# Results of a routed layer fetched by plain indirect reads and added by VectorE, in the last two stages of an attention and mixture-of-experts kernel

## The chip, the cores and the metric

The kernel runs on one core of one Trainium2 chip. The metric is the device time of one launch in microseconds (us). Four compute engines take part: TensorE (PE; its weight loads are listed apart as PEld), VectorE (DVE), ScalarE (ACT) and GpSimd (POOL). SyncE (SP) issues most of the plain DMAs, POOL all the indirect ones. Each engine runs its own instructions strictly in the order in which they are written, and waits on semaphores that other engines and DMAs raise.

## The reference, cut to what matters

Four sequences (B = 4) of T = 2048 tokens with D = 256 columns go through one layer:

```
x = layernorm(x + attention(x))        # 16 heads, causal
x = layernorm(x + moe(x) + shared(x))  # 32 experts, 6 of them per token
moe(x)[t] = sum over the 6 chosen experts e of  weight[t, e] * down_e(relu(up_e x[t])^2)
```

The change touches only the sum over the six experts and the layernorm that follows it. Everything is float32 at the surface.

## The kernel before, in words

Tokens lie in 16 tiles of 128 (NT = 16), in four blocks of four tiles (TPC = 4, NC = 4). For each sequence b the kernel runs `project`, `attend`, `route` and `shared`. `shared` leaves x + shared(x) in DRAM (`acc_dram`) and, for each token, the six places (`slot`) in a list of 128 x 128 rows that is sorted by expert. The token rows are then sent to those places (`x_slots`, 96 indirect DMAs of 128 rows: SENDS = 16 tiles x 6), `routed(b)` runs the experts over the sorted rows in 32 groups of 512 (GROUPS = 32) and stores the weighted results in `y_slots`, and a third part fetches for each token its six rows of `y_slots` and adds them to the accumulator `acc` in SBUF. After that comes the layernorm (`Norm`: `normalise` on DVE, `roots` on ACT, `store` on SP), whose DVE part waits block by block for the sums.

The parts are laid over one another across sequences: sends and adds of earlier sequences lie on POOL inside `attend` of later ones. The order of the stages is: (project, attend, route, shared) for b = 0; the same for b = 1, then routed(0); for b = 2, then routed(1); for b = 3, then routed(2), routed(3) and last. Between stages stands a barrier of all engines. Inside the last two stages nothing else is left to cover the adds:

- routed(3) carries the 96 adds of sequence 2 (`adds`, `final` = 2). routed(2) carries instead the 96 sends of sequence 3. routed(0) and routed(1) carry neither.
- `last` carries the 96 adds of sequence 3 and its layernorm, and nothing else.

An add before the change is one indirect DMA with `compute_op=ALU.add` (L1316 in routed, L1454 in last): it reads 128 rows of 1 KB from `y_slots` and adds them to one tile of `acc` on the way. `adding(n)` gives the order: within a block of four tiles, k (which of the six experts) is the outer loop and the tile t the inner one, so four adds in a row go to four tiles, and add n waits for the landing of add n-4 on the same tile. There is no use of DVE for it.

In `routed` each engine runs a loop over steps s = 0 to 32. What matters of their orders is this:

- DVE, step s: copy the transposed rows of group s (L1361, xt), then relu of group s-1 out of PSUM (L1367, r), then four times `weights` for group s+1 (L1348, a 128x1024 float16 copy of one expert's weights, and L1351, a column). Then step s+1. After the loop, `normalise`.
- POOL, step s: wait for r of group s, h = r*r of group s (L1326), then the low part of h of group s-1 (L1332, hl), then its share of the 96 indirect DMAs: `range(96*s//33, 96*(s+1)//33)`, that is three in 30 of the steps and two in three of them (s = 0, 11, 22). After the loop, `norm.constants`.
- ACT, step s: the other half of xt (L1284), hh of group s-1 (L1290), the four results ys of group s-3 (L1298). PE: transposes of group s+1, z of group s (L1260), o of group s-2 (L1272). SP: the load of group g of `x_slots`, then the store of group g-4 to `y_slots`.

`x_row` holds the rows to be sent. In routed(3) all sends are done, and it isn't used.

Of the kernel before, what the change touches and what calls it, by code (L numbers as in the profile page):

```python
# [7 lines left out]
B, T, D = 4, 2048, 256  # L8
# [5 lines left out]
NGR, EPG, TOPG, TOPK = 8, 4, 4, 6  # L14
EPS = 1e-5
P = 128
# [3 lines left out]
TPC = CH // P  # L20
# [21 lines left out]
SENDS = NT * TOPK  # L42
# [2 lines left out]
PIECES = NX // PIECE  # L45
SPLITS = 6 * PIECES

FIRST, LIMIT, RATE, CARRY = 8, 96, 1.35, 800
VALUES = "values"
ORDER = ((0, 0.35), (VALUES, 0.6), (1, 1.0))  # L50
# [2 lines left out]
def layer(nc, x, xt, wqkv, bqkv, wo, bo, gate, ebias, up, down, rope_cos, rope_sin,  # L53
# [11 lines left out]
    with ctx:  # L65
# [17 lines left out]


        s_sent, *s_added = sems(ctx, "sent", *(f"added{n}" for n in range(TPC)))
        s_ld0, s_ld1, s_st0, s_st1 = sems(ctx, "w_in0", "w_in1", "w_out0", "w_out1")

        qkv_w = sb("qkv_w", [P, C, 2, QKV], f16)
# [94 lines left out]
        for b in range(B):  # L183
            qkv_ctx = ExitStack()
            with qkv_ctx:
                qs = sb("qs", [P, (NH // 2) * T], f16, qkv_ctx)
                ks = sb("ks", [P, NG * T], f16, qkv_ctx)
                vs = sb("vs", [P, NG, NT, 32], f32, qkv_ctx)
                project(nc, sb, pb, sems, retire, b, xt, xhl, qkv_w, bqkv, rope_cos, rope_sin, id16, qs, ks, vs)
                attend(nc, sb, pb, sems, retire, b, qs, ks, vs, attn, id32, id16, idb, fut,  # L190
                       up, down, w_dram, x_row, slot, x_slots, y_slots, acc, acc_dram,
                       s_sent, s_added, [s_ld0, s_ld1], [s_st0, s_st1])
            w_ctx = ExitStack()
            with w_ctx:
                w_all = sb("w_all", [P, NX, WROW], f16, w_ctx)
                ffn_ctx = ExitStack()
                with ffn_ctx:
                    x1 = sb("x1", [P, NT * D], f32, ffn_ctx)
                    x1t = sb("x1t", [P, 2, C, T], f16, ffn_ctx)
                    score = sb("score", [P, NT, NE], f32, ffn_ctx)  # L200
                    route(nc, sb, pb, sems, retire, b, x, w_dram, w_all, attn, wo_w, b_o, gate_w, id32, id16, x1, x1t, x_hl, score)
                    shared(nc, sb, pb, sems, retire, b, w_all, b_e, ones, earlier, upto, below, number, full,
                           x1, x1t, x_row, score, slot[b % 2], tile_e[b % 2], acc_dram[b % 2])
                if b:
                    routed(nc, sb, pb, sems, retire, b - 1, w_all, attn, x_row, slot, tile_e[(b - 1) % 2], x_slots, y_slots,
                           acc, acc_dram, id16, out, s_sent, s_added)
                if b == B - 1:
                    routed(nc, sb, pb, sems, retire, b, w_all, attn, x_row, slot, tile_e[b % 2], x_slots, y_slots,
                           acc, acc_dram, id16, out, s_sent, s_added)
        last(nc, sb, pb, sems, retire, slot, y_slots, acc, acc_dram, out, s_added)  # L210


def w_v(ap, width):
# [959 lines left out]
        retire(S)  # L1173


def routed(nc, sb, pb, sems, retire, b, w_all, attn, x_row, slot, tile_e, x_slots, y_slots, acc, acc_dram, id16, out, s_sent, s_added):

# [10 lines left out]
    with ph:  # L1188
# [15 lines left out]
        s_acc, = sems(ph, "e_acc")  # L1204
# [5 lines left out]
        with ph2:  # L1210
# [92 lines left out]
            @block.gpsimd  # L1303
            def _(pool):
                def send(n):
                    i, k = divmod(n, TOPK)
                    nc.gpsimd.indirect_dma_start(x_slots[(b + 1) % 2], bass.IndirectOffsetOnAxis(slot[(b + 1) % 2][:, i, k:k + 1], 0),
                                                 x_row[:, i, :], None).then_inc(s_sent, 16)

                def add(n):  # L1310
                    i, k, t = adding(n)
                    if n == 0:
                        pool.wait_ge(s_acc, 16)
                    if n >= TPC:
                        pool.wait_ge(s_added[t], 16 * (final * SENDS // TPC + n // TPC))
                    nc.gpsimd.indirect_dma_start(acc[:, i * D:(i + 1) * D], None, y_slots[final % 2],  # L1316
                                                 bass.IndirectOffsetOnAxis(slot[final % 2][:, i, k:k + 1], 0),
                                                 compute_op=ALU.add).then_inc(s_added[t], 16)

                for s in range(GROUPS + 1):  # L1320
                    if s < GROUPS:
                        pool.wait_ge(s_r, s + 1)
                        if s >= NB:
                            pool.wait_ge(s_lo, s - NB + 1)
                            pool.wait_ge(s_hi, s - NB + 1)
                        nc.gpsimd.tensor_tensor(h[s % NB][:, :], r[s % NB][:, :], r[s % NB][:, :], ALU.mult).then_inc(s_h, 1)  # L1326
                    if s >= 1:
                        d = s - 1
                        pool.wait_ge(s_hi, d + 1)
                        if d >= NB:  # L1330
                            pool.wait_ge(s_dn, d - NB + 1)
                        nc.gpsimd.tensor_tensor(hl[d % NB][:, :], h[d % NB][:, :], hh[d % NB][:, :], ALU.subtract).then_inc(s_lo, 1)  # L1332
                    for n in range(SENDS * s // (GROUPS + 1), SENDS * (s + 1) // (GROUPS + 1)):
                        if sends:
                            send(n)
                        if adds:
                            add(n)
                if sends:
                    pool.wait_ge(s_sent, 16 * SENDS * (b + 2))
                norm.constants()  # L1340

            @block.vector
            def _(dve):
                def weights(n):
# [5 lines left out]
                    dve.wait_ge(s_x[g % NXG], 16 * (g // NXG + 1))  # L1350
                    nc.vector.tensor_copy(wc[:, n:n + 1], xg[:, g % NXG, t, bass.ds(e + D, 1)]).then_inc(s_wc, 1)  # L1351

                for n in range(TPC):
                    weights(n)
                for s in range(GROUPS + 1):
                    if s < GROUPS:
                        g = s
                        dve.wait_ge(s_tr, g + 1)
                        if g >= 2:
                            dve.wait_ge(s_z, g - 1)  # L1360
                        nc.vector.tensor_copy(xt_[g % 2][:, 0:2, :], px[0][:, :].rearrange("p (q t) -> p q t", t=CH)).then_inc(s_xd, 1)  # L1361
                    if s >= 1:
                        d = s - 1
                        dve.wait_ge(s_z, d + 1)
                        if d >= NB:
                            dve.wait_ge(s_h, d - NB + 1)
                        nc.vector.tensor_scalar(r[d % NB][:, :], z[d % 2][:, :], 0.0, H_SCALE ** 0.5 / W_UP, ALU.max, ALU.mult).then_inc(s_r, 1)  # L1367
                    for n in range((s + 1) * TPC, min(s + 2, GROUPS) * TPC):
                        weights(n)
                if final is not None:  # L1370
                    norm.normalise(dve, s_added if adds else None)
        retire(S + [s_acc] + norm.S)


class Norm:
# [25 lines left out]
    def normalise(self, dve, s_added):  # L1401
        V = self.nc.vector
        for n in range(NC + 1):
            if n < NC:
                if s_added is not None:
                    for t in range(TPC):
                        dve.wait_ge(s_added[t], 16 * (self.b * SENDS // TPC + TOPK * (n + 1)))  # L1407
# [18 lines left out]
        sp.wait_ge(self.s_out, 16 * NC)  # L1426


def last(nc, sb, pb, sems, retire, slot, y_slots, acc, acc_dram, out, s_added):


    b = B - 1
    ph = ExitStack()
    with ph:
        s_acc, = sems(ph, "l_acc")
        norm = Norm(nc, sb, sems, ph, "ln", acc, out, b)
        ph2 = ExitStack()
        with ph2:  # L1438
# [19 lines left out]
            @block.scalar  # L1458
            def _(act):
# [1 line left out]

            @block.vector
            def _(dve):
                norm.normalise(dve, s_added)
        retire([s_acc] + norm.S)


# [54 lines left out]
```

## Time and profile before

| | us |
|---|---|
| median of 3 runs (lowest, highest) | 3803.45 (3794.78, 3804.7) |
| the profiled execution: its time | 3803.54 |
| its span, first to last instruction | 3801.3 |
| busy in it: PE, DVE, ACT, POOL | 2735.9, 2447.5, 1841.2, 1958.5 |
| routed(3), from its first instruction at 3317.02 to the first of last at 3604.88 | 287.9 |
| last, from 3604.88 to the end of the span | 196.4 |
| mean granted TensorE clock, 1 being full speed | 0.828 |

"Busy" counts the time in which an engine runs an instruction; waiting, branches and the issue of DMAs by SP are not in it. The span is cut into stages by the barriers. The median over runs and the profiled execution agree within 0.1 us. The profile names a time at which an instruction starts, counted from the start of the span, and how long it takes; in square brackets stands how long its engine had been idle before it and what ended that.

### The profile page before, as it was taken

Reading aid. Unit: us, or ns where it says so; the run is one execution under the profiler, and the core shown is the slowest. Engines: PE = TensorE matmul, PEld = TensorE weight load, DVE = VectorE, ACT = ScalarE, POOL = GpSimd, SP = SyncE. Lnnn points to the kernel's source line nnn. Section 1 sums busy time; section 2 is a strip of 40 time slices with the busy share of each in tenths; the row PEclk is TensorE's granted clock in tenths of the full one; section 3 lists DMA queues with packets and bytes.
Section 4 is the critical chain, followed back from the end, with each engine's and each line's share of the span. In section 5 each row is a group of like instructions: output and inputs, shape, how many; then the busy total and the mean of one; then the engine's idle time right before and its main releaser. Section 6 shows DMA issues by size and latency. Waiting matters only on the chain. (4 is left out here: it accounts for less than half of the span.)

```text
span 3801.3 us, 66525 instructions
## 1 busy us (share of the span) xinstructions
PE 2735.9 (72%) x23052; PEld 1378.4 (36%) x23052; DVE 2447.5 (64%) x5727; ACT 1841.2 (48%) x2933; POOL 1958.5 (52%) x1911
## 2 busy tenths in 40 slices
PE   5999977799996766699986766589997756456400
PEld 3222334322233555322232555322232455355300
DVE  7889845889875454889882555778883555464400
ACT  4467663457774344457664344446666334333200
POOL 5234355422335433444677433434578556588687
PEclk8689898679998888779997888768898878788755
DMA  2232342000103355111345155211244356677745
GB/s 78 95 120 107 134 188 87 12 34 28 42 30 140 101 164 158 35 54 68 62 59 158 56 166 159 94 45 62 60 59 59 125 185 205 214 173 189 184 69 86
DMA packets 251198, 393.62 MB, mean 104 GB/s; under 512 B 20976, under 2 KB 219888, under 8 KB 247792
## 3 DMA queue, kind: packets, MB, share of 16 engines
q1 hardware_dynamic: 173488, 263.50, 20.9%
q0 software_dynamic: 77376, 125.88, 14.8%
q8 instruction: 184, 3.01, 0.3%
q14 instruction: 150, 1.23, 0.1%
HBM read 201.08 MB, written 187.70 MB: 102 GB/s over the span
## 5 line engine op out<-in xcount | busy, mean ns | idle before, releaser
L777 DVE TENSOR_REDUCE mxp<-mx 128x1 f32<-128x512 f32 (+3 forms) x2560 | 1392.2, 603 | 239.1 <-PE mx L578 115.3
L680 ACT ACTIVATE pt<-sc 128x1024 f32<-128x1024 f32 (+3 forms) x1280 | 1096.4, 894 | 649.4 <-PE sc L600 643.8
L574 PE MATMUL mx<-ks,qs 48*128 48x512 f16 (+3 forms) x2560 | 844.8, 394 | 86.2 <-DVE mxp L777 55.6
L615 PE MATMUL pv<-pt,vs 128*32 128x512 f32 (+3 forms) x5120 | 664.3, 594 | 58.2 <-POOL pt L750 56.1
L600 PE MATMUL sc<-qs,ks 50*128 50x512 f16 (+3 forms) x2560 | 633.0, 376 | 47.2 <-ACT pt L680 29.8
L750 POOL TENSOR_SCALAR_AFFINE_SELECT pt<-pt 128x512 f32<-128x512 f32 x256 | 196.8, 770 | 902.3 <-ACT pt L680 901.2
L574 PEld LDWEIGHTS mx<-ks,qs 48*128 48x128 f16 x2560 | 210.3, 96 | 811.5 <-DVE mxp L777 722.0
L1348 DVE COPY wt<-w_all 128x1024 f16 x512 | 311.8, 611 | 223.1 <-issue 175.8
L1241 PE MATMUL px<-id,attn 128*128 128x128 f16 x2048 | 181.5, 259 | 363.8 <-DMA attn<-x_slots 346.9
L1326 POOL TENSOR_TENSOR h<-r 128x512 f32<-128x512 f32 x128 | 152.1, 1188 | 420.9 <-DVE r L1367 387.2
L736 POOL DMA_INDIRECT acc<-y_slots,slot x192 | 298.8, 1556 | 48.1 <-issue 46.3
L727 POOL DMA_INDIRECT x_slots<-x_row,slot x288 | 278.9, 968 | 73.6 <-issue 73.6
L1241 PEld LDWEIGHTS px<-id,attn 128*128 128x128 f16 x2048 | 156.0, 118 | 393.6 <-DMA attn<-x_slots 373.8
L1290 ACT ACTIVATE hh<-h 128x512 f16<-128x512 f32 x128 | 80.6, 630 | 425.9 <-POOL h L1326 419.1
L578 PE MATMUL mx<-fut,idb 64*128 64x128 bf16 (+1 forms) x2048 | 271.6, 226 | 0.0
L1260 PE MATMUL z<-xt,wt 128*128 128x128 f16 x3072 | 250.2, 253 | 1.2 <-DVE xt L1361 1.1
L600 PEld LDWEIGHTS sc<-qs,ks 50*128 50x128 f16 x2560 | 176.9, 97 | 187.0 <-ACT pt L680 110.0
L1260 PEld LDWEIGHTS z<-xt,wt 128*128 128x128 f16 x3072 | 234.8, 117 | 2.0 <-DVE xt L1361 2.0
L578 PEld LDWEIGHTS mx<-fut,idb 64*128 64x128 bf16 x2048 | 195.8, 107 | 82.4 <-issue 38.5
L1284 ACT ACTIVATE xt<-px 128x1024 f16<-128x1024 f16 x128 | 131.7, 1029 | 180.8 <-PE px L1241 180.6
L1272 PE MATMUL o<-wt,hh 128*128 128x256 f16 x1024 | 191.3, 289 | 35.6 <-POOL hl L1332 35.4
L1298 ACT ACTIVATE ys<-o,wc 128x256 f32<-128x256 f32 x512 | 198.7, 470 | 13.1 <-PE o L1272 13.1
(164 smaller groups left out, 3823.7 us busy)
## 6 DMA issues: line engine op xcount, KB each, us to landing
attn<-x_slots SPq DMA_DIRECT2D x128, 576.0 KB, 5.5
y_slots<-ys SPq DMA_DIRECT2D x128, 512.0 KB, 3.5
x_slots<-empty SPq DMA_DIRECT2D x64, 576.0 KB, 4.9
w_all<-w_dram SPq DMA_DIRECT2D x16, 2304.0 KB, 19.9
w_dram<-w_out POOLq DMA_DIRECT2D x12, 768.0 KB, 4.0
xs<-xt SPq DMA_DIRECT2D x16, 512.0 KB, 4.3
xin<-x SPq DMA_DIRECT2D x16, 512.0 KB, 6.1
acc_dram<-x SPq DMA_DIRECT2D x4, 2048.0 KB, 6.3
```

The source lines that it names most:

```text
L574: mm = nc.tensor.matmul(mx[at % NMX][:, 0:w], qs[lo:lo + M_ROW, q0:q0 + P], ks[lo:lo + M_ROW, kcol(c) + c0:kcol(c) + c0 + w], start=True, ...
L578: mm = nc.tensor.matmul(mx[at % NMX][:, w - P + half * HALF:w], idb[lo:lo + HALF, half, :], fut[lo:lo + HALF, half, half * HALF:P], start= ...
L600: mm = nc.tensor.matmul(sc[at % NSC][:, par, 0:CH - r], ks[lo:lo + M_ROW + 2, kcol(c) + j * P:kcol(c) + (j + 1) * P], qs[lo:lo + M_ROW + 2 ...
L615: mm = nc.tensor.matmul(pv[32 * h:32 * h + 32, r:CH], vs[:, QGR[c], j, :], pt[k % NP][:, h, r:CH], start=(j == 0), stop=(k in ends), tile_ ...
L680: nc.scalar.activation(pt[k % NP][:, 2 * pair:2 * pair + 2, r:CH], sc[at % NSC][:, :, 0:CH - r], ACT.Exp, scale=DH ** -0.5).then_inc(s_ex, 1)
L727: nc.gpsimd.indirect_dma_start(x_slots[(b - 1) % 2], bass.IndirectOffsetOnAxis(slot[(b - 1) % 2][:, i, k:k + 1], 0), xr[:, i, :], None).th ...
L736: nc.gpsimd.indirect_dma_start(acc[:, i * D:(i + 1) * D], None, y_slots[b % 2], bass.IndirectOffsetOnAxis(slot[b % 2][:, i, k:k + 1], 0), ...
L777: nc.vector.reduce_max(mxp[c % 2][:, piece, col:col + 1], mx[at % NMX][:, 0:w], AX.X).then_inc(s_red, 1)
L1241: mm = nc.tensor.transpose(px[q // 2][:, q % 2 * CH + t * P:q % 2 * CH + (t + 1) * P], xh_[:, g % NXG, t, q * P:(q + 1) * P], id16[:, :])
L1260: mm = nc.tensor.matmul(z[g % 2][:, t * P:(t + 1) * P], w[:, c, wh, :], xt_[g % 2][:, xh * C + c, t * P:(t + 1) * P], start=(k == 0), stop ...
L1298: nc.scalar.activation(ys[d % NYS][:, t, :], o[d % 2][t // 2][:, t % 2 * D:(t % 2 + 1) * D], ACT.Copy, scale=wc[:, d * TPC + t:d * TPC + t ...
L1348: nc.vector.tensor_copy(wt[n % NW][:, :], w_all[:, bass.ds(e, 1), :].rearrange("p o c -> p (o c)")).then_inc(s_wt, 1)
```

## The change: what it does

In routed(3) and last, the accumulating DMA becomes a plain indirect read into one of twelve buffers of 128x256 float32 (`yg`, NYG = 12), and DVE adds the buffer to `acc` with one `tensor_tensor` (`total`). In routed(3) the buffers lie in the unused `x_row`, in last in SBUF of their own. The adds in `attend` stay as they were.

The waits: read n waits, from n = 12 on, until add n-12 is done (`s_sum`). Add n waits for its read (`s_got`), from n = 4 on for add n-4, and the first of a stage for the load of `acc` from DRAM, for which POOL waited before. In routed(3), DVE does at the end of step s, behind `weights`, the adds whose reads POOL issued in its step s-1; after the loop the last three, and then the whole of `normalise`. In last, the 24 adds of a block stand in `normalise` ahead of the block's statistics.

```diff
@@ routed, POOL
                 def add(n):
                     i, k, t = adding(n)
-                    if n == 0:
-                        pool.wait_ge(s_acc, 16)
-                    if n >= TPC:
-                        pool.wait_ge(s_added[t], 16 * (final * SENDS // TPC + n // TPC))
-                    nc.gpsimd.indirect_dma_start(acc[:, i * D:(i + 1) * D], None, y_slots[final % 2],
-                                                 bass.IndirectOffsetOnAxis(slot[final % 2][:, i, k:k + 1], 0),
-                                                 compute_op=ALU.add).then_inc(s_added[t], 16)
+                    if n >= NYG:
+                        pool.wait_ge(s_sum, n - NYG + 1)
+                    nc.gpsimd.indirect_dma_start(yg[:, n % NYG, :], None, y_slots[final % 2],
+                                                 bass.IndirectOffsetOnAxis(slot[final % 2][:, i, k:k + 1], 0)).then_inc(s_got[n % NYG], 16)
@@ routed, DVE
+                def total(n):
+                    if n == 0:
+                        dve.wait_ge(s_acc, 16)
+                    dve.wait_ge(s_got[n % NYG], 16 * (n // NYG + 1))
+                    if n >= TPC:
+                        dve.wait_ge(s_sum, n - TPC + 1)
+                    at = adding(n)[0] * D
+                    nc.vector.tensor_tensor(acc[:, at:at + D], acc[:, at:at + D], yg[:, n % NYG, :], ALU.add).then_inc(s_sum, 1)
+
                 for n in range(TPC):
                     weights(n)
                 for s in range(GROUPS + 1):
...
                     for n in range((s + 1) * TPC, min(s + 2, GROUPS) * TPC):
                         weights(n)
+                    if adds and s:
+                        for n in range(SENDS * (s - 1) // (GROUPS + 1), SENDS * s // (GROUPS + 1)):
+                            total(n)
+                if adds:
+                    for n in range(SENDS * GROUPS // (GROUPS + 1), SENDS):
+                        total(n)
                 if final is not None:
-                    norm.normalise(dve, s_added if adds else None)
+                    norm.normalise(dve, s_sum if adds else None)
@@ Norm.normalise
+                if total is not None:
+                    for m in range(n * TPC * TOPK, (n + 1) * TPC * TOPK):
+                        total(m)
+                if s_sum is not None:
+                    dve.wait_ge(s_sum, (n + 1) * TPC * TOPK)
@@ last, POOL
                 norm.constants()
-                pool.wait_ge(s_acc, 16)
                 for n in range(SENDS):
                     i, k, t = adding(n)
-                    if n >= TPC:
-                        pool.wait_ge(s_added[t], 16 * (b * SENDS // TPC + n // TPC))
-                    nc.gpsimd.indirect_dma_start(acc[:, i * D:(i + 1) * D], None, y_slots[b % 2],
-                                                 bass.IndirectOffsetOnAxis(slot[b % 2][:, i, k:k + 1], 0),
-                                                 compute_op=ALU.add).then_inc(s_added[t], 16)
+                    if n >= NYG:
+                        pool.wait_ge(s_sum, n - NYG + 1)
+                    nc.gpsimd.indirect_dma_start(yg[:, n % NYG, :], None, y_slots[b % 2],
+                                                 bass.IndirectOffsetOnAxis(slot[b % 2][:, i, k:k + 1], 0)).then_inc(s_got[n % NYG], 16)
```

## Rows read from the trace of the kernel before

**Rows 1.** Chain that ended last, by line, and its last two links (start, us, what).

```profile
by line: POOL acc L1454 3.8%; issue 0.8%; DMA acc<-acc_dram 0.2%; DMA acc<-y_slots,slot 0.1%; DVE acc L1419 0.1%; POOLq L1438 0.0%; DVE n_st L1409 0.0%; DVEq L1438 0.0%; DVE n_mv L1412 0.0%; DVE n_rstd L1416 0.0%; DVEq L1407 0.0%
...
3786.75 1.85 POOLq L1438
3788.91 3.87 DMA acc<-y_slots,slot
```

**Rows 2.** Line 1454: durations in ns (min/median/max), first and last start, idle before.

```profile
L1454 POOL DMA_INDIRECT acc<-y_slots,slot x96: 1546/1547/1565, 3613.0 to 3788.9; - x96
  issue: 28.9, 95
  DMA acc<-acc_dram: 8.0, 1
```

**Rows 3.** Timeline of the start and the end of last: start, us, engine, line.

```profile
3604.88 0.10 POOL L1392 MEMSET n_eps<- 128x1 f32 x1 [13.56 <-POOLq L118]
...
3788.91 1.55 POOL L1454 DMA_INDIRECT acc<-y_slots,slot  x1 [0.30 <-issue]
3792.90 1.41 DVE L1409 BATCH_NORM_STATS2 n_st<-acc 128x6 f32<-128x256 f32 x4 [41.10 <-DMA acc<-y_slots,slot]
```

**Rows 4.** Line 1326 on POOL, in the windows of routed(1), routed(2) and routed(3).

```profile
L1326 POOL TENSOR_TENSOR h<-r x32: 1039/1096/1308, 2173.5 to 2376.7; 128x512 f32<-128x512 f32 x32
L1326 POOL TENSOR_TENSOR h<-r x32: 1035/1050/1299, 3067.2 to 3290.7; 128x512 f32<-128x512 f32 x32
L1326 POOL TENSOR_TENSOR h<-r x32: 1041/1624/1649, 3335.3 to 3576.5; 128x512 f32<-128x512 f32 x32
```

**Rows 5.** Groups by line, 3300 to 3640: busy us, mean ns, idle before.

```profile
L1316 POOL DMA_INDIRECT acc<-y_slots,slot x96 | 151.5, 1578 | 24.4 <-issue 23.2 <-POOL hl L1332 0.5
L1332 POOL TENSOR_TENSOR hl<-h,hh 128x512 f16<-128x512 f32 x32 | 50.4, 1574 | 0.0
L1326 POOL TENSOR_TENSOR h<-r 128x512 f32<-128x512 f32 x32 | 46.7, 1459 | 41.1 <-DVE r L1367 41.1
```

**Rows 6.** Timeline of POOL in routed(2): one step that waited for r.

```profile
3168.44 1.04 POOL L1326 TENSOR_TENSOR h<-r 128x512 f32<-128x512 f32 x1 [3.85 <-DVE r L1367]
3169.44 1.34 POOL L1332 TENSOR_TENSOR hl<-h,hh 128x512 f16<-128x512 f32 x1
3170.93 1.04 POOL L1307 DMA_INDIRECT x_slots<-x_row,slot  x1 [0.15 <-POOL hl L1332]
3172.28 0.98 POOL L1307 DMA_INDIRECT x_slots<-x_row,slot  x1 [0.30 <-issue]
3173.56 0.97 POOL L1307 DMA_INDIRECT x_slots<-x_row,slot  x1 [0.30 <-issue]
```

**Rows 7.** Timeline at the end of routed(2): the last send and its landing.

```profile
3300.53 0.97 POOL L1307 DMA_INDIRECT x_slots<-x_row,slot  x1 [0.30 <-issue]
3303.03 0.10 POOL L1392 MEMSET n_eps<- 128x1 f32 x1 [1.53 <-DMA x_slots<-x_row,slot]
```

**Rows 8.** DMA issues in 3320 to 3600: median us from issue to landing, last.

```profile
attn<-x_slots SPq DMA_DIRECT2D x30, 576.0 KB, 6.0
y_slots<-ys SPq DMA_DIRECT2D x32, 512.0 KB, 3.5
```

**Rows 9.** Timeline in routed(3), DVE and POOL: relu, weights (first), next step.

```profile
3334.54 0.69 DVE L1367 TENSOR_SCALAR r<-z 128x512 f32<-128x512 f32 x1 [0.25 <-PE z L1260]
3335.29 0.43 DVE L1348 COPY wt<-w_all 128x1024 f16 x1
3335.32 1.29 POOL L1326 TENSOR_TENSOR h<-r 128x512 f32<-128x512 f32 x1 [32.19 <-DVE r L1367]
...
3338.34 0.68 DVE L1361 COPY xt<-px 128x1024 f16<-128x1024 f16 x1
...
3338.94 0.68 DVE L1367 TENSOR_SCALAR r<-z 128x512 f32<-128x512 f32 x1
```

**Rows 10.** DVE groups of two-input operations, whole span: busy us, mean ns, idle.

```profile
L410 DVE TENSOR_TENSOR rot<-rc,rs 128x320 f32<-128x320 f32 x64 | 57.3, 896 | 0.0
L396 DVE TENSOR_TENSOR qkv<-pj,b_qkv 128x384 f32<-128x384 f32 x64 | 34.8, 543 | 12.0 <-PE pj L293 12.0
L1129 DVE TENSOR_TENSOR pmax<-bsc 128x256 f32<-128x256 f32 x4 | 1.7, 425 | 0.1
```

**Rows 11.** Timeline at the end of routed(3): DVE's statistics and scaling.

```profile
3593.19 1.39 DVE L1409 BATCH_NORM_STATS2 n_st<-acc 128x6 f32<-128x256 f32 x4
3594.51 0.36 DVE L1412 BATCH_NORM_AGGREGATE n_mv<-n_st 128x2 f32<-128x6 f32 x4
3599.34 0.17 DVE L1416 RECIPROCAL n_rstd<-n_sd 128x4 f32<-128x4 f32 x1
3599.54 1.38 DVE L1419 TENSOR_SCALAR acc<-acc,n_mv,n_rstd 128x256 f32<-128x256 f32 x4
```

More of the change, by code:

```diff
@@ L46 @@
 SPLITS = 6 * PIECES
+NYG = 12
 FIRST, LIMIT, RATE, CARRY = 8, 96, 1.35, 800
@@ L85, in layer @@
         s_sent, *s_added = sems(ctx, "sent", *(f"added{n}" for n in range(TPC)))
+        s_got = sems(ctx, *(f"got{n}" for n in range(NYG)))
         s_ld0, s_ld1, s_st0, s_st1 = sems(ctx, "w_in0", "w_in1", "w_out0", "w_out1")
@@ L205, in layer @@
                     routed(nc, sb, pb, sems, retire, b - 1, w_all, attn, x_row, slot, tile_e[(b - 1) % 2], x_slots, y_slots,
-                           acc, acc_dram, id16, out, s_sent, s_added)
+                           acc, acc_dram, id16, out, s_sent, s_got)
                 if b == B - 1:
                     routed(nc, sb, pb, sems, retire, b, w_all, attn, x_row, slot, tile_e[b % 2], x_slots, y_slots,
-                           acc, acc_dram, id16, out, s_sent, s_added)
-        last(nc, sb, pb, sems, retire, slot, y_slots, acc, acc_dram, out, s_added)
+                           acc, acc_dram, id16, out, s_sent, s_got)
+        last(nc, sb, pb, sems, retire, slot, y_slots, acc, acc_dram, out, s_got)
 def w_v(ap, width):
@@ L1173, in shared, with routed @@
         retire(S)
-def routed(nc, sb, pb, sems, retire, b, w_all, attn, x_row, slot, tile_e, x_slots, y_slots, acc, acc_dram, id16, out, s_sent, s_added):
+def routed(nc, sb, pb, sems, retire, b, w_all, attn, x_row, slot, tile_e, x_slots, y_slots, acc, acc_dram, id16, out, s_sent, s_got):
     f32, f16 = mybir.dt.float32, mybir.dt.float16
@@ L1203, in routed @@
         s_x, s_y = [s_x0, s_x1, s_x2], [s_y0, s_y1, s_y2]
-        s_acc, = sems(ph, "e_acc")
+        s_acc, s_sum = sems(ph, "e_acc", "e_sum")
+        yg = x_row[:, :, :].rearrange("p i c -> p (i c)")[:, 0:NYG * D].rearrange("p (n d) -> p n d", d=D)
         xg = attn[:, 0:NXG * TPC * XROW].rearrange("p (n t c) -> p n t c", n=NXG, t=TPC)
@@ L1369, in _ @@
                         weights(n)
+                    if adds and s:
[4 more added lines that the diff above has]
+                        total(n)
                 if final is not None:
-                    norm.normalise(dve, s_added if adds else None)
-        retire(S + [s_acc] + norm.S)
+                    norm.normalise(dve, s_sum if adds else None)
+        retire(S + [s_acc, s_sum] + norm.S)
 class Norm:
@@ L1399, in roots, with normalise @@
                                       mybir.ActivationFunctionType.Sqrt, bias=self.eps[:, :]).then_inc(self.s_sd, 1)
-    def normalise(self, dve, s_added):
+    def normalise(self, dve, s_sum, total=None):
         V = self.nc.vector
@@ L1404, in normalise @@
             if n < NC:
-                if s_added is not None:
-                    for t in range(TPC):
-                        dve.wait_ge(s_added[t], 16 * (self.b * SENDS // TPC + TOPK * (n + 1)))
+                if total is not None:
[3 more added lines that the diff above has]
+                    dve.wait_ge(s_sum, (n + 1) * TPC * TOPK)
                 for i in range(n * TPC, (n + 1) * TPC):
@@ L1426, in store, with last @@
         sp.wait_ge(self.s_out, 16 * NC)
-def last(nc, sb, pb, sems, retire, slot, y_slots, acc, acc_dram, out, s_added):
+def last(nc, sb, pb, sems, retire, slot, y_slots, acc, acc_dram, out, s_got):
     b = B - 1
@@ L1434, in last @@
     with ph:
-        s_acc, = sems(ph, "l_acc")
+        s_acc, s_sum = sems(ph, "l_acc", "l_sum")
+        yg = sb("yg", [P, NYG, D], mybir.dt.float32, ph)
         norm = Norm(nc, sb, sems, ph, "ln", acc, out, b)
@@ L1463, in _, with total @@
             def _(dve):
-                norm.normalise(dve, s_added)
-        retire([s_acc] + norm.S)
+                def total(n):
+                    if n == 0:
+                        dve.wait_ge(s_acc, 16)
+                    dve.wait_ge(s_got[n % NYG], 16 * (SENDS // NYG + n // NYG + 1))
+                    if n >= TPC:
+                        dve.wait_ge(s_sum, n - TPC + 1)
+                    at = adding(n)[0] * D
+                    nc.vector.tensor_tensor(acc[:, at:at + D], acc[:, at:at + D], yg[:, n % NYG, :], ALU.add).then_inc(s_sum, 1)
+                norm.normalise(dve, s_sum, total)
+        retire([s_acc, s_sum] + norm.S)
 def kernel(**inputs):
```

## The prediction, written before the changed kernel was run

> **What bounds the kernel now.** I read the chain of waits first, since it says which work the end hangs on: its named last part is line 1454 on POOL, 3.8% of the span, and then one landing of 3.87 us [rows 1]. So last is bound by POOL making the adds. The row of that line gives 96 pieces of 1.547 us, 28.9 us of issue between them in 95 gaps (0.30 each), and 8.0 us before the first, spent on the load of acc [rows 2]. Their pitch is (3788.91 - 3612.99)/95 = 1.85 us. The landing stands at both ends: the last add's instruction ends at 3788.91 + 1.55 = 3790.46, its data have landed at 3788.91 + 3.87 = 3792.78 (2.32 us later), and the statistics start at 3792.90, 0.12 us after that [rows 1, 3].
>
> In routed(3) I look at the pace of line 1326, h, one per group: (3576.5 - 3335.3)/31 = 7.78 us, against 6.55 in routed(1), where POOL has no indirect DMA, and 7.21 in routed(2) with the sends [rows 4]. POOL's work per group is 1.46 + 1.57 + 96/33 x (1.578 + 0.30) = 8.5 us by the rows, a little above the pace, as the spans of h and hl overlap by some 0.6 [rows 5]. So POOL sets the pace of routed(3) too, by about 1.2 us a group over routed(1).
>
> **Price of a plain read.** No row shows a plain indirect read. The nearest is the send, an indirect write of rows of 1152 bytes without addition: 0.97 to 1.04 us, 0.30 between [rows 6]. The other end is the accumulating read, 1.55 [rows 2]. Below the send there is no reason to go: the number of rows is the same, 128. I take 0.98 and a pitch of 1.28; it is near the send, because the addition is what goes away. The landing behind the instruction is 3303.03 - 3301.50 = 1.53 us for a send with nothing beside it [rows 7] and 2.32 for an accumulating read, also alone. In routed(3) it lies beside loads that take 6.0 and stores that take 3.5 us for four times its bytes [rows 8]; 3.5 is the upper end. I take 2.3 in last, and 2.4 in routed(3): a plain read should need less than 2.32 alone, and the traffic gives that back.
>
> **Price of an add on DVE.** 128x256 float32 with two inputs in SBUF took 0.425 us [rows 10]; back to back, the instruction behind starts some 0.35 later (the pitch of xt to r is 0.60 for 0.68, so 0.08 overlaps [rows 9]).
>
> **last.** POOL no longer waits for acc: its first read starts at 3604.88 + 0.10 + 0.30 = 3605.3 [rows 3]. The 96th starts 95 x 1.28 = 121.6 later, ends at +0.98, lands at +2.3, is added after 0.12 + 0.35: statistics start at 3730.7 instead of 3792.90. Behind them nothing changes. Gain 62.2 us. Cover: DVE has 1.28 us per read and needs 0.35 and its waits. It starts 8 us late, for acc, with six reads landed or on the way, against twelve buffers, so POOL does not stop. If acc came later than 12 x 1.28 = 15 us, POOL would wait. The statistics and scaling of a block (1.4 + 0.4 + 0.2 + 1.4 = 3.4 us) hold DVE up by under three reads.
>
> **routed(3).** POOL's own share falls to about 2.4 (h and hl) + 2.9 x 1.28 = 6.1 us a group; if that were all, the pace would fall to that of routed(2). But the place of the adds makes a new wait. In step s DVE makes r of group s-1, then weights, then the adds whose reads POOL issues in its step s-1; and POOL begins that step only once r of group s-1 is there. So DVE asks for data whose fetch its own relu has just released. Behind the waiting add on DVE stand xt and r of the next step; PE waits for xt (z), POOL for r, ACT for h. The loop, in one step with three reads:
> - r ends, h starts: 3335.32 - 3335.23 = 0.09 [rows 9];
> - h, hl, three reads to the end of the third, from a step in which POOL had waited for r just so: 3174.53 - 3168.44 = 6.09 [rows 6];
> - landing 2.4; wait and start 0.12; add 0.35; xt 0.60; r 0.68 [rows 9].
>
> That is 7.93 + 2.4 = 10.33 us. Weights, 3335.29 to 3338.34, 3.05 us [rows 9], are hidden under POOL's 6.09. The two-group path over the load of x (issue of x, 6.0 us, transposes, weights, xt, r, h, ys) is some 14 us for two steps, under 20.7. Three of the steps have two reads and save 1.28 each. From the first h to the last: 31 x 10.33 - 3.8 = 316.4 against 241.2 [rows 4], 75.2 us more.
>
> The tail: after the last h come 6.09, hl and its gap 1.49 and three more reads 3.60 [rows 6], 2.3 + 0.12 + 0.35: 13.95. Then all four blocks of the layernorm, which now stand behind all adds: 4 x (1.32 + 0.28) + 4 x (0.20 + 1.30) = 12.4 [rows 11]; before, two blocks' statistics were done early. 26.35 against 3600.92 - 3576.5 = 24.4: 2 us more.
>
> **Sum.** 3803.54 (the profiled execution's own time; the span is 3801.3) + 75.2 + 2.0 - 62.2 = 3818.5; the median of the runs, 3803.45, is 0.1 less, so I say 3818.
>
> One rule bears on this and speaks against the change. The rows show the cost of two inputs in SBUF: 320 columns took 896 ns beside POOL's multiplications, while 384 columns with one input in PSUM took 543 [rows 10]. The Trainium skill ("SBUF — State Buffer", section "Who interferes with whom") has a DVE instruction with two SBUF inputs contend with a GpSimd one that reads SBUF, the later one blocking in full. In routed(3) the adds would by this be free of h and hl, since the loop puts them behind the reads. Whether the making of descriptors, which reads the places in slot, counts as reading is what the fourth rival below prices.
>
> **Rivals.**
> 1. The landing is short, and the change wins. Place: the same loop. Each 0.1 us of landing is 3.2 us of the kernel over 32 waits. At 1.53 us, as a lone send has it, the step is 9.46, routed(3) gains 31 x 9.46 - 3.8 - 241.2 = 48.3 and 1.2 in the tail, last falls by 63: 3803.5 - 13.5 = 3790. The sign turns at 1.93 us; faster by over 0.3% (11.4 us, about what a measurement can tell from no change) needs less than 1.57. For it: 1.53 is measured. Against: that is a write with no load or store beside it; here 576 KB of x are under way in most of the step.
> 2. The loop does not close, as if the reads ran a step ahead: the pace becomes routed(2)'s 7.21 [rows 4], 31 x 7.21 = 223.5, a gain of 17.7 less 2 in the tail, with 62.2 in last: 3726. Against it stand the orders of DVE and POOL in the code; for it only that I may have misread them.
> 3. A plain read costs POOL what the accumulating one does. Pitch 1.85: the step is 12.05, routed(3) 31 x 12.05 - 5.6 - 241.2 = 126.8 longer and 5.4 in its tail; last gains only the 8.0 us of the load less 0.5: 3928. For it: both read 128 rows of 1 KB. Against: the send's 0.97 with as many rows.
> 4. Each add takes the port from POOL while it makes a descriptor, and puts off each read in last by its 0.35: 33.6 us, so 3852. Against it: sends ran beside DVE's weight copies in routed(2) at 0.97 to 1.04 us [rows 6], and the accumulating reads at 1.578 there against 1.547 alone [rows 2, 5], so such sharing cost 0.03.
>
> **How the numbers follow.** The forecast 0.68, with its own range 3793 to 3852 (landing 1.6 to 3.5 us); rival 1 0.15, rival 2 0.05, rival 3 0.05, rival 4 0.07. Of the forecast's share 0.26 lies under 3815 (landing below 2.3 us) and 0.42 above. Slower: 0.42 + 0.05 + 0.07 = 0.54; within 0.3%: 0.26; faster: 0.20. The range reaches from 3785, past rival 1's point, to 3852; below it lies rival 2 with a few in a hundred of rival 1, above it rival 3 and part of rival 4.
>
> **What would show it.** Last: indirect reads at a pitch of 1.28 us, statistics of the fourth block 62 us earlier in the stage. In routed(3): h every 10.3 us; DVE idle some 4 to 5 us a step ahead of its adds with the DMA from y_slots named; POOL idle ahead of each h for DVE's r, where it hardly idled before. The forecast is wrong if h comes at 7 us, if the plain read takes over 1.2 us, or if DVE waits for PE or x and not for the reads.

## The result and the profile after

| | before | after |
|---|---|---|
| median of the runs, us | 3799.89 (4 runs) | 3850.03 (4 runs, 3841.43 to 3856.18) |
| ratio, 95% interval | | 1.0131 [1.0105, 1.0156] |
| the profiled execution: time, span | 3803.54, 3801.3 | 3849.32, 3847.1 |
| start of routed(3) | 3317.0 | 3310.8 |
| routed(3), us | 287.9 | 403.9 |
| last, us | 196.4 | 132.5 |

The kernel became 1.3% slower. The two stages moved in opposite ways, by far more than the sum shows: 116.0 us lost in routed(3), 63.9 won in last. The 6.3 us by which routed(3) starts earlier lie in code that the change doesn't touch; they are variation between executions. 116.0 - 63.9 - 6.3 = 45.8 us is the difference of the spans.

**last.** The chain of waits of the changed kernel, by line, then line 1474 (indirect reads) with its idle time and who ended it:

```profile
by line: POOL yg L1474 2.0%; issue 0.7%; DMA yg<-y_slots,slot 0.3%; DVE acc L1439 0.1%; DVE n_st L1429 0.1%; DVE acc L1490 0.1%; POOLq L1459 0.0%; DVE n_mv L1432 0.0%; DVEq L1459 0.0%; DVE n_rstd L1436 0.0%; POOLq L122 0.0%; POOL n_eps L141
```

```profile
L1474 POOL DMA_INDIRECT yg<-y_slots,slot x96: 940/946/2019, 3715.3 to 3835.4; - x96
  issue: 28.3, 92
  DVE acc L1490: 1.2, 4
```

Where POOL's accumulating DMA held 3.8% of the span [rows 1], the plain read holds 2.0%. It costs 0.95 us instead of 1.55 [rows 2], at a pitch of (3835.4 - 3715.3)/95 = 1.26, and POOL waits for a buffer only four times, 1.2 us in all. The end of the stage on the timeline:

```profile
3835.35 0.95 POOL L1474 DMA_INDIRECT yg<-y_slots,slot  x1 [0.30 <-issue]
...
3838.16 0.42 DVE L1490 TENSOR_TENSOR acc<-acc,yg 128x256 f32<-128x256 f32 x1 [0.88 <-DMA yg<-y_slots,slot]
3838.62 1.41 DVE L1429 BATCH_NORM_STATS2 n_st<-acc 128x6 f32<-128x256 f32 x4
```

The last read ends at 3835.35 + 0.95 = 3836.30 and is added at 3838.16. With the 0.12 us from landing to the instruction that waits for it [rows 3], a read with nothing big beside it lands 3838.16 - 0.12 - 3836.30 = 1.74 us behind its instruction.

**routed(3).** The row of h (the square on POOL, one per group) in the stage gives the pace, (3685.6 - 3329.0)/31 = 11.50 us, against 7.78 in [rows 4]:

```profile
L1329 POOL TENSOR_TENSOR h<-r x32: 1038/1147/1287, 3329.0 to 3685.6; 128x512 f32<-128x512 f32 x32
```

(The line numbers of one and the same instruction shift by a few from kernel to kernel; in routed(3), `x_row` is the memory of the twelve buffers.) Who waited for whom there (us in all, times, longest), in 3320 to 3690:

```profile
ACT hh L1296 <- POOL h L1329: 270.5, 32, 9.9
POOL h L1329 <- DVE r L1379: 205.1, 32, 32.1
DVE acc L1363 <- DMA x_row<-y_slots,slot: 184.8, 71, 5.3
```

This is a ring: ScalarE waits for POOL, POOL for VectorE's relu, VectorE for reads that POOL issued. One turn of it on the timeline:

```profile
3654.65 1.15 POOL L1329 TENSOR_TENSOR h<-r 128x512 f32<-128x512 f32 x1 [5.19 <-DVE r L1379]
...
3654.89 1.20 DVE L1351 COPY wt<-w_all 128x1024 f16 x1
...
3656.07 1.31 DVE L1351 COPY wt<-w_all 128x1024 f16 x1
...
3657.25 0.98 POOL L1320 DMA_INDIRECT x_row<-y_slots,slot  x1 [0.15 <-POOL hl L1335]
...
3657.95 0.36 SPq L1232 DMA_DIRECT2D y_slots<-ys  x1
...
3658.40 0.46 SPq L1228 DMA_DIRECT2D attn<-x_slots  x1
3658.53 0.95 POOL L1320 DMA_INDIRECT x_row<-y_slots,slot  x1 [0.30 <-issue]
...
3659.79 0.95 POOL L1320 DMA_INDIRECT x_row<-y_slots,slot  x1 [0.30 <-issue]
3660.33 0.43 DVE L1363 TENSOR_TENSOR acc<-acc,x_row 128x256 f32<-128x256 f32 x1 [2.49 <-DMA x_row<-y_slots,slot]
3664.95 0.76 DVE L1363 TENSOR_TENSOR acc<-acc,x_row 128x256 f32<-128x256 f32 x2 [4.20 <-DMA x_row<-y_slots,slot]
3665.63 0.69 DVE L1373 COPY xt<-px 128x1024 f16<-128x1024 f16 x1
3666.23 0.68 DVE L1379 TENSOR_SCALAR r<-z 128x512 f32<-128x512 f32 x1
...
3666.99 1.15 POOL L1329 TENSOR_TENSOR h<-r 128x512 f32<-128x512 f32 x1 [6.26 <-DVE r L1379]
```

The first read, issued before SP's two big transfers, is added 2.1 us behind its instruction. The second and third come behind the store to y_slots (512 KB, 3657.95) and the load of x (576 KB, 3658.40), and both are there only at 3664.95, 4.2 us after POOL had ended the third. In this step the turn takes 12.3 us, 4.2 of them for the wait from the end of the third read to its add. It is one of the longer steps: from 3596 to 3667 six steps took 11.3 to 12.3 us, with 3.1 to 4.4 for that wait.

### The profile page after: what moved, and what is told of

Read it like the earlier page. It is cut to its first block and busy times, and to the rows that moved or that the text cites. A ratio compares the mean times of both kernels' runs of the same rounds, so it can differ in the third digit from the quotient of the medians.

```text
span 3847.1 us, 66887 instructions
## 1 busy us (share of the span) xinstructions
PE 2768.3 (72%) x23052; PEld 1414.1 (37%) x23052; DVE 2519.6 (65%) x5919; ACT 1839.3 (48%) x2933; POOL 1846.1 (48%) x1911
## 3 DMA queue, kind: packets, MB, share of 16 engines
q0 software_dynamic: 58944, 125.88, 12.3%
## 5 line engine op out<-in xcount | busy, mean ns | idle before, releaser
L1247 PE MATMUL px<-id,attn 128*128 128x128 f16 x2048 | 194.2, 270 | 440.9 <-DMA attn<-x_slots 287.2
L1351 DVE COPY wt<-w_all 128x1024 f16 x512 | 308.3, 606 | 178.5 <-issue 132.5
L1329 POOL TENSOR_TENSOR h<-r 128x512 f32<-128x512 f32 x128 | 142.5, 1113 | 582.0 <-DVE r L1379 577.9
L1247 PEld LDWEIGHTS px<-id,attn 128*128 128x128 f16 x2048 | 167.8, 123 | 469.7 <-DMA attn<-x_slots 308.3
L1266 PE MATMUL z<-xt,wt 128*128 128x128 f16 x3072 | 274.2, 267 | 5.2 <-DVE xt L1373 5.1
L1266 PEld LDWEIGHTS z<-xt,wt 128*128 128x128 f16 x3072 | 258.5, 125 | 6.4 <-DVE xt L1373 6.4
L1304 ACT ACTIVATE ys<-o,wc 128x256 f32<-128x256 f32 x512 | 198.7, 471 | 11.3 <-PE o L1278 11.3
```

Of the source, the lines that this page charges most:

```text
L1247: mm = nc.tensor.transpose(px[q // 2][:, q % 2 * CH + t * P:q % 2 * CH + (t + 1) * P], xh_[:, g % NXG, t, q * P:(q + 1) * P], id16[:, :])
L1266: mm = nc.tensor.matmul(z[g % 2][:, t * P:(t + 1) * P], w[:, c, wh, :], xt_[g % 2][:, xh * C + c, t * P:(t + 1) * P], start=(k == 0), stop ...
L1304: nc.scalar.activation(ys[d % NYS][:, t, :], o[d % 2][t // 2][:, t % 2 * D:(t % 2 + 1) * D], ACT.Copy, scale=wc[:, d * TPC + t:d * TPC + t ...
L1351: nc.vector.tensor_copy(wt[n % NW][:, :], w_all[:, bass.ds(e, 1), :].rearrange("p o c -> p (o c)")).then_inc(s_wt, 1)
```

## The experiments

The pace named below is always that of h in routed(3), from its first to its last start. "Against" names the median of the kernel before in the same series of runs.

**The change in last alone** (routed(3) adds by accumulating DMAs as before):

```diff
 # routed, POOL
-nc.gpsimd.indirect_dma_start(yg[:, n % NYG, :], None, ...).then_inc(s_got[n % NYG], 16)
+nc.gpsimd.indirect_dma_start(acc[:, i * D:(i + 1) * D], None, ..., compute_op=ALU.add).then_inc(s_added[t], 16)
 # routed, DVE: no total(n)
```

> The change in last alone; routed(3) adds by accumulating DMAs as before. Theory (the whole loss lies in routed(3), where each step waits for the reads that its own relu releases; last gains by itself): last takes 132 to 133 us against 196.4 before, routed(3) stays at 287 to 289 us, the kernel comes out 62 to 64 us below before, near 3738. Rival (last owes part of its length to what routed(3) leaves behind, or the loss is spread over both): last over 140 us or routed(3) over 300.

Measured: 3726.5 against 3792.55, ratio 0.9815 [0.9789, 0.9842], 66 us less. routed(3) ran from 3311.0 to 3596.3, 285.3 us, and last took 3728.9 - 3596.3 = 132.6. The two rows, h in routed(3) and the first instruction of last:

```profile
L1332 POOL TENSOR_TENSOR h<-r x32: 1041/1552/1639, 3328.7 to 3567.9; 128x512 f32<-128x512 f32 x32
...
3596.30 0.10 POOL L1398 MEMSET n_eps<- 128x1 f32 x1 [13.54 <-POOLq L122]
```

The gain of last stands by itself, and the whole loss belongs to routed(3). The kernel gained 2 us more than the 62 to 64 that I had expected, and routed(3) came out 2 us under my 287 to 289.

**Adds one step later.** With the edit below, LAG = 2; the changed kernel is LAG = 1.

```diff
-if adds and s:
-    for n in range(SENDS * (s - 1) // (GROUPS + 1), SENDS * s // (GROUPS + 1)):
+if adds and s >= LAG:
+    for n in range(SENDS * (s - LAG) // (GROUPS + 1), SENDS * (s - LAG + 1) // (GROUPS + 1)):
         total(n)
 # after the loop: the rest, from SENDS * (GROUPS + 1 - LAG) // (GROUPS + 1) on
```

> The changed kernel with one difference: in routed(3) DVE's step s adds the reads of POOL's step s-2 instead of s-1 (four rounds of buffers, all needed waits kept). Theory A (the step is a loop through the landing): the wait has a whole step more, the loop opens, h comes every 7.0 to 7.8 us instead of 11.5, routed(3) takes 265 to 290 us and the kernel 3715 to 3745. Rival B (the adds cost by what they are: 1.3 us of DVE per step, two inputs in SBUF, traffic of the reads): the number of adds and reads is the same, so h still comes every 10.5 us or more and the kernel stays over 3815.

Measured: 3731.15 against 3792.55, ratio 0.9838 [0.9821, 0.9856]; pace (3563.0 - 3324.2)/31 = 7.70 us; routed(3) 286.4. The rows of h and of the add with its wait, and behind them the add with its wait in the changed kernel, over the whole stage:

```profile
L1330 POOL TENSOR_TENSOR h<-r x32: 1038/1133/1290, 3324.2 to 3563.0; 128x512 f32<-128x512 f32 x32
...
L1364 DVE TENSOR_TENSOR acc<-acc,x_row x96: 406/415/2861, 3331.7 to 3575.4; 128x256 f32<-128x256 f32 x96
  DMA x_row<-y_slots,slot: 8.1, 6
```
```profile
L1363 DVE TENSOR_TENSOR acc<-acc,x_row x96: 417/425/1964, 3333.3 to 3698.0; 128x256 f32<-128x256 f32 x96
...
  DMA x_row<-y_slots,slot: 193.7, 76
```

The same 96 reads and adds, 8.1 us of waiting for reads instead of 193.7, and routed(3) is 117.5 us shorter than in the changed kernel (1.3% slower becomes 1.6% faster). The place of the adds in DVE's order made the loss, not what they cost. The second half of the finding is less pleasant: routed(3) is no faster than with accumulating DMAs, 286.4 against 285.3.

**The load of x cut, then the store to y_slots cut**, in two kernels:

```diff
+if adds and g >= NXG:
+    sp.dma_start(xg[:, g % NXG, 0, 0:16], x_slots[b % 2][g * CH:g * CH + P, 0:16]).then_inc(s_x[g % NXG], 16)
```
```diff
+if adds:
+    sp.dma_start(y_slots[b % 2][d * CH:d * CH + P, 0:16], ys[d % NYS][:, 0, 0:16]).then_inc(s_y[d % NYS], 16)
```

> The changed kernel, but in routed(3) the loads of x_slots from the fourth group on fetch 16 columns of one tile instead of the whole 576 KB (so its results are of stale rows). Asks what holds up the landing of the second and third read of a step, about 4.2 us behind the instruction where the last read of the kernel, alone, needs 1.75. Theory C (they stand behind the load of x that SP issues in the same stretch): the last read of a step lands 1.8 to 2.3 us behind its instruction and h comes every 9.3 to 9.9 us. Rival D (it is the store to y_slots, or the reads themselves one behind the other): landing stays over 3.3 us and the pace over 10.8.

> The changed kernel, but in routed(3) the stores to y_slots write 16 columns of one tile instead of 512 KB (so last sums stale rows). Theory C (the load of x holds up the reads): the landing of the last read of a step falls by under 0.8 us, h still comes every 10.7 us or more, since the load then even starts at the same time. Rival D (the store holds them up, or both share alike): landing falls by 1 us or more, and the pace under 10.5.

Measured, one profile each (3796.08 and 3801.68 us). Without the load of x, the rows of h and of the third read and the adds behind it:

```profile
L1332 POOL TENSOR_TENSOR h<-r x32: 1039/1147/1291, 3331.4 to 3632.4; 128x512 f32<-128x512 f32 x32
...
3501.03 0.95 POOL L1323 DMA_INDIRECT x_row<-y_slots,slot  x1 [0.30 <-issue]
...
3503.64 0.76 DVE L1366 TENSOR_TENSOR acc<-acc,x_row 128x256 f32<-128x256 f32 x2 [1.55 <-DMA x_row<-y_slots,slot]
```

The pace is 9.71 us and the third read is added 1.66 us after its instruction. Without the store to y_slots, the same rows, and the landing of the load of x:

```profile
L1332 POOL TENSOR_TENSOR h<-r x32: 1040/1148/1293, 3328.4 to 3638.8; 128x512 f32<-128x512 f32 x32
...
3503.20 0.95 POOL L1323 DMA_INDIRECT x_row<-y_slots,slot  x1 [0.31 <-issue]
...
3506.20 0.76 DVE L1366 TENSOR_TENSOR acc<-acc,x_row 128x256 f32<-128x256 f32 x2 [2.26 <-DMA x_row<-y_slots,slot]
...
attn<-x_slots SPq DMA_DIRECT2D x24, 576.0 KB, 4.0
```

The pace is 10.01, the third read is added 2.05 us after its instruction, and the load of x itself lands 4.0 us after its issue, where it takes 6.1 in the changed kernel:

```profile
attn<-x_slots SPq DMA_DIRECT2D x30, 576.0 KB, 6.1
```

So my theory C held for the pace of the first kernel (its read came even a little sooner than my 1.8 to 2.3 us) and fell for the second: I had the store as harmless. Taking away either of the two shortens a step by 1.5 to 1.8 us.

**Both cut:**

> The changed kernel with both transfers of SP in routed(3) cut to 16 columns of one tile (loads of x_slots from the fourth group on, all stores to y_slots), so its results are of stale rows. With one of the two cut, h came every 9.7 or 10.0 us instead of 11.5. Theory E (a read lands after what SP has put in front of it, both transfers together; either alone is over before the last read of the step): with neither, the last read lands 1.6 to 1.9 us behind its instruction, as alone, and the pace is 9.3 to 9.7 us, hardly under that without the x load. Rival F (each transfer adds its own share to the landing, 1.8 and 1.5 us): the two gains add up, 11.5 - 1.8 - 1.5, and the pace is under 8.6.

Measured: 3795.81 us (one profile), h and the third read:

```profile
L1335 POOL TENSOR_TENSOR h<-r x32: 1038/1147/1289, 3340.7 to 3633.3; 128x512 f32<-128x512 f32 x32
...
3505.51 0.95 POOL L1326 DMA_INDIRECT x_row<-y_slots,slot  x1 [0.30 <-issue]
...
3508.26 0.43 DVE L1369 TENSOR_TENSOR acc<-acc,x_row 128x256 f32<-128x256 f32 x1 [0.69 <-DMA x_row<-y_slots,slot]
```

Pace 9.44, and 1.80 us to the add, against 3838.16 - 3836.30 = 1.86 for the lone read of last. The two gains don't add up (rival F wanted under 8.6), theory E holds: the read lands late because store and load together are under way in front of it. Single steps vary, so here is the mean over the 27 steps with three reads that each trace shows whole, from the end of the third read to the start of the last add: 3.72 us in the changed kernel, 1.76 without the load, 2.09 without the store, 1.83 without both. Behind either transfer alone a read thus lands nearly as if neither were there. Whether it stands behind the two in a queue or shares the way with them, these runs don't separate. What is left at 9.44 is the ring itself: about 7.9 us and a landing of 1.6.

**Adds three steps behind; and POOL's reads ahead of h.** The first is LAG = 3. The second keeps LAG = 1 and moves POOL's reads:

```diff
 for s in range(GROUPS + 1):
+    if adds:
+        for n in range(SENDS * s // (GROUPS + 1), SENDS * (s + 1) // (GROUPS + 1)):
+            add(n)
     if s < GROUPS:
         pool.wait_ge(s_r, s + 1)
```

> As the kernel with adds two steps behind, but three behind, still placed after the weights of the step. That kernel's pace in routed(3) was 7.70 us, as before the change (7.78), though the adds waited only 8.1 us in all for their reads. Theory G (what is left is the path over the load of x: load, weights, adds, xt, r, h, ys, next load; the adds lie on it by their own time): waiting was no longer the cause, so the third step of distance gives nothing: pace 7.6 to 7.8, kernel within 6 us of the one with two. Rival H (the rest is still waiting for reads, POOL for buffers or DVE for landings): pace under 7.45 and the kernel 8 us or more faster.

> The changed kernel with the adds of step s still those of POOL's step s-1, but POOL issues its three reads of a step ahead of its wait for r, h and hl instead of behind them. Then a read no longer hangs on the relu of the same step, and the loop (r, h, hl, reads, landing, adds, xt, r) opens by POOL's order alone. Theory A: pace 7.0 to 7.8 us, kernel 3715 to 3745, like the kernel with the adds a step later. Rival: what counts is how far in steps the adds stand behind, or DVE's work; then the pace stays over 10 us and the kernel over 3790.

Measured: 3728.42, ratio 0.9826 [0.9792, 0.9859], and 3729.87, ratio 0.9821 [0.9789, 0.9853], against 3796.77. h of the first kernel, then of the second:

```profile
L1330 POOL TENSOR_TENSOR h<-r x32: 1038/1147/1288, 3320.9 to 3560.7; 128x512 f32<-128x512 f32 x32
```
```profile
L1332 POOL TENSOR_TENSOR h<-r x32: 1038/1147/1291, 3331.1 to 3572.9; 128x512 f32<-128x512 f32 x32
```

7.74 and 7.80 us. Opening the ring at its other end, on POOL, does the same as opening it on DVE, and more distance gives nothing.

**Adds three steps behind and right behind r**, where DVE waits for x anyway:

```diff
+if adds and s >= LAG:
+    for n in range(SENDS * (s - LAG) // (GROUPS + 1), SENDS * (s - LAG + 1) // (GROUPS + 1)):
+        total(n)
 for n in range((s + 1) * TPC, min(s + 2, GROUPS) * TPC):
     weights(n)
```

> Adds three steps behind and placed between r and the weights of a step, where DVE waits for the load of x anyway, instead of behind the weights. Theory G (adds behind the weights lengthen the path over the load of x by their 1.1 us every second step at least): the pace falls from 7.7 to 7.0 to 7.4 us, routed(3) by 10 to 20 us, the kernel to 3705 to 3720, below the one with the change in last alone. Rival J (the pace of 7.7 is set by traffic of the reads or by the port that DVE and POOL share): no place of the adds helps, pace over 7.55, kernel over 3722.

Measured: 3727.91, ratio 0.9816 [0.9785, 0.9847]; pace (3565.5 - 3333.2)/31 = 7.49. The row of h:

```profile
L1330 POOL TENSOR_TENSOR h<-r x32: 1046/1147/1297, 3333.2 to 3565.5; 128x512 f32<-128x512 f32 x32
```

The pace lies between what G and J expected, and the kernel's time where J had it, over 3722: the pace fell by 0.25 us against three steps behind and behind the weights, the kernel's time not by anything that its interval tells. The timeline has a reason:

```profile
3450.06 0.68 DVE L1380 TENSOR_SCALAR r<-z 128x512 f32<-128x512 f32 x1
...
3450.66 2.89 DVE L1364 TENSOR_TENSOR acc<-acc,x_row 128x256 f32<-128x256 f32 x3
3450.82 1.15 POOL L1330 TENSOR_TENSOR h<-r 128x512 f32<-128x512 f32 x1 [1.72 <-DVE r L1380]
3451.94 1.33 POOL L1336 TENSOR_TENSOR hl<-h,hh 128x512 f16<-128x512 f32 x1
...
3453.47 0.41 DVE L1352 COPY wt<-w_all 128x1024 f16 x1
```

Three adds take 2.89 us there, until POOL's hl is done (1.33 us from 3451.94). Beside POOL's reads three take 1.09, as this row of the kernel two sections below shows:

```profile
3445.45 1.09 DVE L1373 TENSOR_TENSOR acc<-acc,x_row 128x256 f32<-128x256 f32 x3
...
3445.60 1.09 POOL L1321 DMA_INDIRECT x_row<-y_slots,slot  x1 [0.31 <-issue]
```

The weight copies were not free of such a hold-up either. In the turn of the changed kernel shown above, two of them take 1.20 and 1.31 us beside POOL's h and hl, while behind the adds one takes 0.41 (3453.47). So the new place puts the adds where the copies had been held up: part of what the adds lose, the copies win.

**The same place, but one input in SBUF:**

```diff
-nc.vector.tensor_tensor(acc[:, at:at + D], acc[:, at:at + D], yg[:, n % NYG, :], ALU.add)
+nc.vector.reduce_max(acc[:, at:at + 1], yg[:, n % NYG, :], mybir.AxisListType.X)
```

> As the kernel with adds three steps behind and ahead of the weights, but in routed(3) the add (two inputs in SBUF) is replaced by a maximum over the same buffer's 256 columns (one input in SBUF, one column out), so the sums of sequence 2 are left out. In the kernel with adds, three of them right behind r took 2.89 us, beside POOL's h and hl, where three of them need 1.1 by their pitch. Theory K (a DVE operation with two inputs in SBUF is held up while POOL runs its tensor operations): the three maxima take 1.1 to 1.4 us in the same place, the pace falls from 7.49 to 7.2 us or less. Rival L (DVE is held up there by something else, such as landing data or the semaphores of the adds): they still take over 2.3 us.

Measured, one profile (3721.09 us):

```profile
3445.43 0.68 DVE L1380 TENSOR_SCALAR r<-z 128x512 f32<-128x512 f32 x1
3446.02 1.06 DVE L1364 TENSOR_REDUCE acc<-x_row 128x1 f32<-128x256 f32 x3
...
3446.19 1.04 POOL L1330 TENSOR_TENSOR h<-r 128x512 f32<-128x512 f32 x1 [2.63 <-DVE r L1380]
```
```profile
L1330 POOL TENSOR_TENSOR h<-r x32: 1040/1042/1297, 3329.3 to 3557.2; 128x512 f32<-128x512 f32 x32
```

1.06 us in the same place, beside the same h: rival L, landing data or the semaphores, is out, as both were there too. Theory K fits, but this kernel doesn't show that it is the second input: the maximum also writes one column where the add writes 256, and the weight copies, which read only one tile of SBUF, are held up as well. K's second half fell: the pace is (3557.2 - 3329.3)/31 = 7.35, not 7.2 or less. The Trainium skill ("SBUF — State Buffer", "Who interferes with whom") says: "A DVE instruction with two SBUF inputs contends with a GpSimd instruction that reads SBUF". The 2.89 us of the adds and the 1.06 of the maximum agree with it.

**Weight copies first, then adds, then what needs x**, in all four routed stages, the last adds inside `normalise`:

```diff
-for n in range((s + 1) * TPC, min(s + 2, GROUPS) * TPC):
-    weights(n)                      # copy of weights, wait for x, column
+ns = range((s + 1) * TPC, min(s + 2, GROUPS) * TPC)
+es = [copies(n) for n in ns]        # copies of weights
+sums()                              # routed(3): the adds of step s - 3
+for n, e in zip(ns, es):
+    column(n, e)                    # wait for x, column
```

> In all four routed stages the four weight copies of a group are done first, right behind r, without waiting for x; the four columns, which need x, come after them; in routed(3) the adds, three steps behind, stand between the two, and the last adds stand in normalise, block by block. Theory G (the pace of 7.5 to 7.8 is the path over the load of x, on which three weight copies lay): x landed to xt shortens from 3.0 to about 0.7 us, every two steps; pace in routed(3) 6.5 to 7.1 us, routed(0) and (1) from 6.6 to 5.6 to 6.3, kernel 3640 to 3700. Rival (the pace is set by what DVE, POOL and DMA have to do in a step, in whatever order): pace over 7.4, kernel over 3715.

and the same split with accumulating DMAs in routed(3):

> The same split of weight copies and columns, but routed(3) adds by accumulating DMAs as before the change; last is as changed. Asks what the plain reads are worth in routed(3) once DVE's path is short. Theory: POOL sets routed(3)'s pace here with 1.85 us per add, so it stays at 7.5 to 7.8 us there while the other three stages gain as in the other kernel; the kernel lies 15 to 40 us above it. Rival (the x path set it here too): pace under 7.2, the two kernels within 10 us.

Measured: 3696.01, ratio 0.9746 [0.9717, 0.9774], and 3714.62, ratio 0.9788 [0.9759, 0.9817], against 3790.66. h in routed(3), first with plain reads, then with accumulating DMAs:

```profile
L1330 POOL TENSOR_TENSOR h<-r x32: 1038/1046/1482, 3300.3 to 3521.4; 128x512 f32<-128x512 f32 x32
```
```profile
L1332 POOL TENSOR_TENSOR h<-r x32: 1040/1614/1637, 3311.5 to 3550.6; 128x512 f32<-128x512 f32 x32
```

7.13 and 7.71 us. With accumulating DMAs POOL holds the pace where it was, and that kernel lies 18.6 us above the other; both are as expected. With plain reads DVE's shorter path is worth something, and the first of the two beats every other kernel here. Its time is just inside my 3640 to 3700, but the paces are not where I had them: I had forecast 6.5 to 7.1 in routed(3), and 5.6 to 6.3 in routed(0) and (1), where 6.45 and 6.40 came out. The kernel before has 6.67 and 6.55 there, and the changed kernel, whose code in these stages is the same, 6.61 and 6.49, so little of the difference is sure. So the weight copies behind the wait for x were a small part of the pace; what sets the rest, beyond the load itself (6 us), I have not separated.

## Why the prediction was right or wrong

The forecast said 3818, slower. The kernel is slower, by 50.1 us on the medians where 15 were forecast; the time of 3850 lies at the upper edge of the range, which ends at 3852. Step by step:

- **last**: right. Forecast gain 62.2, measured 63.9. The plain read is 0.95 us (taken 0.98) with the same 0.30 between; the first starts 0.67 us after the stage's first instruction, not 0.4. DVE kept up as said.
- **The ring in routed(3)**: right in its mechanism. The parts other than the landing came out nearly as taken: 3660.74 - 3654.65 = 6.09 from h to the end of the third read, then 0.60 from xt to r and 3666.99 - 3666.23 = 0.76 from r to h. Only the adds took more: in most steps two of them stand behind the last landing, not one (3665.63 - 3664.95 = 0.68 in the step shown, 0.57 on the mean of the 27 steps, taken 0.35). That the ring is the cause is shown from both ends: with the adds one step later, or with POOL's reads ahead of h, the 116 us are gone.
- **The landing in routed(3)** is the step that failed: "I take 2.3 in last, and 2.4 in routed(3): a plain read should need less than 2.32 alone, and the traffic gives that back." Alone it does need less, 1.74. The traffic takes far more: the pace of 11.50, with the 3.8 us of the three short steps shared out, is 11.62, and less the 7.93 of the other terms it leaves 3.7 us, of which about 0.2 are the second add. The mean of the 27 steps gives 3.72 - 0.12 = 3.6 us of landing, 1.2 more than taken. That reaches even the 3.5 that I had as the upper end, from a store of four times the size [rows 8]. The error was to price the read by one transfer beside it. In the ring the store and the load of x are issued just ahead of the second read (3657.95, 3658.40 and 3658.53 in the step shown), and the cut transfers show that it is the two together that hold it up. Cost of the step, with the second add in it: 31 x (11.50 - 10.33) + 3.8 = 40.1 us.
- **The tail**: forecast 2.0 us longer; from the last h to the first instruction of last it is 3714.63 - 3685.6 = 29.0 against 28.4, 0.6 longer.
- Summed: the forecast's 15.0 + 40.1 (landing and second add) - 1.4 (tail) - 1.7 (last) - 6.3 (earlier stages) = 45.7 against the measured 45.8.
- **Luck in the time**: with this landing the forecast's own sum gives 3818 + 40 = 3858, outside the range. That 3850 is inside owes to the other three terms, 9.4 us together, of which the 6.3 of the earlier stages have nothing to do with the change.

Of the rivals, the short landing (3790) did not come; nor did the ring that doesn't close (3726), though it is what the kernel with adds one step later turned into, at 3731 and with a pace of 7.70, not the 7.21 I had put there. A plain read as dear as an accumulating one is refuted at 0.95 us. The port rival had 3852, and the time of 3850 looks like its point, but only by coincidence: it put 33.6 us on last, and last came out at 132.5 us with a pitch of 1.26 beside DVE's adds. Where POOL runs tensor operations the adds are held up (2.89 us against 1.09); the ring kept them apart, as the prediction said.

## What to carry to other kernels

When work is moved to a second engine, write down for each wait which instruction of the waiting engine the awaited work itself hangs on; if it is one just issued, put the wait a step later, before measuring anything else: here that one number in an index turned +1.3% into -1.6%. Price a small transfer's landing by what is queued in the same few microseconds, not by its own size or by one neighbour. And look at each stage of a change by itself: the gain of 64 us in last was hidden by the loss of 116, and an engine that is relieved (POOL in routed(3)) gives nothing until the path behind it is shortened too.

## What the runs showed of the hardware

- An indirect read of 128 rows of 1 KB took POOL 0.95 us plain and 1.55 us accumulating; it landed 1.74 us behind the instruction alone (accumulating: 2.32), and about 3.6 us with a store of 512 KB and a load of 576 KB under way.
- Taking away the store shortened the landing of the load from 6.1 to 4.0 us. The last read of a step was added 3.72 us behind its instruction on the mean with store and load ahead of it, 1.76 with the store alone, 2.09 with the load alone and 1.83 with neither.
- Three float32 adds of 256 columns, both inputs in SBUF, took 2.89 us beside POOL's two tensor operations and 1.09 beside one of its indirect reads, which took 1.09 there instead of 0.95; a reduction with one SBUF input and one column out took 1.06 beside the tensor operations. A float16 copy of 1024 columns from SBUF to SBUF took 1.20 and 1.31 beside them, and 0.41 without.
